# Query and key projections in two row tiles of 64 rows; transposed values in the main bank

**Profile.** The page is one execution under the profiler, slowest core; times in us unless marked ns, Lnnn a source line. Parts: engine busy times, 40 slices in busy tenths (PEclk is TensorE's granted clock), DMA queues, the critical chain, the costliest instruction groups (busy, mean ns, idle before and its releaser), DMA issues.

```text
span 269.3 us, 5225 instructions
## 1 busy us (share of the span) xinstructions
PE 249.4 (93%) x2040; PEld 222.6 (83%) x2040; DVE 183.6 (68%) x405; ACT 136.1 (51%) x265; POOL 127.7 (47%) x132
## 2 busy tenths in 40 slices
PE   2999959897999996999589999999999999999995
PEld 2788747796999995888478989989899899998995
DVE  0357859999969899979985657984953634552421
ACT  1007622876668855788326434422744564753500
POOL 3297899996132191699993000001930992530000
PEclk9999979999999999999979999999999999999999
DMA  6962724414000031112432000000130153000011
GB/s 208 401 200 97 268 80 116 158 41 120 2 0 1 2 104 54 39 43 78 121 113 83 0 2 0 0 2 0 54 104 0 39 167 109 0 2 0 0 41 40
DMA packets 13208, 19.49 MB, mean 72 GB/s; under 512 B 1136, under 2 KB 8448, under 8 KB 13184
## 3 DMA queue, kind: packets, MB, share of 16 engines
q1 hardware_dynamic: 13184, 19.16, 22.0%
HBM read 18.11 MB, written 1.05 MB: 71 GB/s over the span
## 4 chain that ended last, share of the span: by engine, by line
PE 73%; DVE 17%; DMA 3%; POOL 3%; issue 2%; ACT 1%; SPq 0%; DVEq 0%; POOLq 0%; ACTq 0%
PE psum L352 70%; DVE nk L744 2%; DVE wmix L835 2%; DVE hid_l L841 2%; DVE ks L780 1%; DMA wtok_sb<-wtok_t 1%; DMA raw<-w 1%; POOL w2l L675 1%; DVE wmix L833 1%; POOL w2h L668 1%; DVE wterm L826 1%; DVE wterm L829 1%; DVE acc L866 1%; PE psum L391 1%; DVE nk L805 1%
## 5 line engine op out<-in xcount | busy, mean ns | idle before, releaser
L841 DVE TENSOR_TENSOR hid_l<-hid,hid_h 128x512 fp32r<-128x512 f32 (+1 forms) x80 | 60.1, 770 | 35.7 <-ACT hid L617 35.5
L616 ACT ACTIVATE hid_h<-psum,keep_sb 128x512 fp32r<-128x512 f32 (+1 forms) x80 | 48.4, 605 | 66.6 <-PE psum L352 54.6
L352 PE MATMUL psum<-w2h,hid_h 128*128 128x256 f32 x256 | 73.2, 286 | 0.0
L352 PE MATMUL psum<-w2l,hid_h 128*128 128x256 f32 x256 | 72.5, 283 | 0.0
L352 PE MATMUL psum<-w2h,hid_l 128*128 128x256 f32 x256 | 72.5, 283 | 0.0
L352 PE MATMUL psum<-x2t_h,w1h 128*128 128x512 f32 (+1 forms) x160 | 58.6, 366 | 2.3 <-DVE x2t_l L811 1.1
L352 PE MATMUL psum<-x2t_l,w1h 128*128 128x512 f32 (+1 forms) x160 | 56.4, 353 | 0.0
L352 PE MATMUL psum<-x2t_h,w1l 128*128 128x512 f32 (+1 forms) x160 | 55.9, 350 | 0.0
L352 PEld LDWEIGHTS psum<-w2h,hid_h 128*128 128x128 f32 x256 | 49.1, 192 | 2.3
L352 PEld LDWEIGHTS psum<-w2l,hid_h 128*128 128x128 f32 x256 | 49.1, 192 | 1.8
L352 PEld LDWEIGHTS psum<-w2h,hid_l 128*128 128x128 f32 x256 | 49.0, 191 | 0.0
(11 more groups left out here) (87 smaller groups left out, 281.7 us busy)
## 6 DMA issues: line engine op xcount, KB each, us to landing
raw<-w SPq DMA_DIRECT2D x48, 256.0 KB, 2.8
xt<-x_t SPq DMA_DIRECT2D x8, 384.0 KB, 4.6
out<-acc SPq DMA_DIRECT2D x8, 128.0 KB, 2.2
wtok_sb<-wtok_t SPq DMA_DIRECT2D x2, 384.0 KB, 4.6
b_sb<-b_rows SPq DMA_DIRECT2D x1, 512.0 KB, 3.6
keep_sb<-keep SPq DMA_DIRECT2D x1, 482.5 KB, 6.3
acc<-setup SPq DMA_DIRECT2D x1, 416.0 KB, 6.4
hid<-setup SPq DMA_DIRECT2D x1, 128.0 KB, 6.2
```

The costliest lines, as they stand in the source:

```text
L352: return pe.matmul(o, a, b, start=first, stop=last, skip_group_check=not group)
L616: act.activation(hid_h[:, fc, 0:width], ps, ACT.Relu, bias=b1)
L841: dve.tensor_tensor(hid_l[:, fc, 0:width], hid[:, k % HR, 0:width], hid_h[:, fc, 0:width].bitcast(F32), ALU.subtract).then_inc(hidl_ready, 1)
```

**Old kernel.**

- time, median of 3 runs: 272.98 us (272.92 to 274.35)
- the profiled execution's own time; its span: 271.33 us; 269.3 us
- mean granted TensorE clock, share of full speed: 0.987
- TensorE busy, of the span: 249.4 us (93%)
- VectorE busy: 183.6 us (68%)
- ScalarE busy: 136.1 us (51%)
- shares of the chain that ended last: TensorE 73%, VectorE 17%, DMA 3%, GpSimd 3%

**Reference program.**

```python
def _L0_attn_ref(x, W_DQ, W_UQ, W_DKV, W_UKV, W_QR, W_KR, W_O, q_norm_w, k_norm_w):
    ...                                             # t = 512, d = 256, 16 heads of 16
    xh = x.reshape(b, t, H, HD).transpose(0, 2, 1, 3)
    q_c = jnp.einsum('bhtl,dl->bhtd', jnp.einsum('bhtd,ld->bhtl', xh, W_DQ), W_UQ)
    q_c_norm = _rms_norm(q_c, q_norm_w)
    ...
    kv = jnp.einsum('bhtl,dl->bhtd', jnp.einsum('bhtd,ld->bhtl', xh, W_DKV), W_UKV)
    k_c, v_c = (kv[..., :HD], kv[..., HD:])
    k_c_norm = _rms_norm(k_c, k_norm_w)
    ...
    scores = jnp.einsum('bhqd,bhkd->bhqk', q, k) * scale
    attn = jax.nn.softmax(scores + causal, axis=-1)
    ...
h = _L0_tok_ref(x, ...)                             # 64 images of 16 tokens, 256 features
h = h + _L0_attn_ref(_layernorm(h), ...)
h = h + _L0_ffn_ref(_layernorm(h), ...)             # 4 experts of 1024, routed per token
```

**Patch.** The block-diagonal weights have no element between the first 64 and the last 64 features of a chunk. The queries and keys of a chunk now come from two products with 64 rows (features) and 128 moving columns each (64 of queries, 64 of keys), one for each half of the features, where there was one with 128 rows and 256 moving columns. The first half's results go to the first 256 columns of the main bank, the second half's to those of the side bank. The transposed values move to columns 256 to 511 of the main bank.

`squares` reads both banks. `norm_qk` normalises in four operations, one for each bank and for keys and queries, where it had two. `values` waits for `sq_ready` (the squares of its group) instead of `proj_done` (its projections). The fixed orders of the engines stay as they are.

```diff
+        def both_banks(g):
+            m = (0, 2, 4, 6, 4, 6, 4, 6)[g]
+            return psum[:, m:m + 2, 0:D]
...
                 for c in range(NC_):
-                    mm(main_bank(g)[:, c * 2 * P:(c + 1) * 2 * P], hnt[:, g % 4, c, :],
-                       wbd[:, 0:2, :].rearrange("p a b -> p (a b)"), True, True)
+                    for half, b in enumerate((main_bank(g), side_bank(g))):
+                        rows = slice(half * P // 2, (half + 1) * P // 2)
+                        mm(b[:, c * P:(c + 1) * P], hnt[rows, g % 4, c, :], wbd[rows, 0:2, rows], True, True)
                 for c in range(NC_):
-                    r = mm(side_bank(g)[:, c * P:(c + 1) * P], wbd[:, 3, :], hnt[:, g % 4, c, :], True, True)
+                    r = mm(main_bank(g)[:, D + c * P:D + (c + 1) * P], wbd[:, 3, :], hnt[:, g % 4, c, :], True, True)
                 r.then_inc(proj_done, 1)
...
             def squares(g):
                 act.wait_ge(proj_done, g + 1)
-                act.activation(nk[:, g % 4, :, :].rearrange("p a (c f) -> p c a f", c=NC_),
-                               main_bank(g).rearrange("p (c a f) -> p c a f", c=NC_, a=2),
-                               ACT.Square).then_inc(sq_ready, 1)
+                act.activation(nk[:, g % 4, :, :], both_banks(g), ACT.Square).then_inc(sq_ready, 1)
...
             def values(g):
-                dve.wait_ge(proj_done, g + 1)
+                dve.wait_ge(sq_ready, g + 1)
                 if g >= 2:
                     dve.wait_ge(v_ready, g - 1)
-                dve.transpose(vt[:, g % 2, :, :], side_bank(g)[:, 0:D].rearrange("p (c t) -> p c t", c=NC_)).then_inc(vt_ready, 1)
+                dve.transpose(vt[:, g % 2, :, :], main_bank(g)[:, D:2 * D].rearrange("p (c t) -> p c t", c=NC_)).then_inc(vt_ready, 1)
...
-                dve.tensor_tensor(kn, ps[:, :, 1], rb[:, :, 1], ALU.mult).then_inc(kn_ready, 1)
-                dve.tensor_tensor(qn, ps[:, :, 0], rb[:, :, 0], ALU.mult)
+                for r in range(2):
+                    k = dve.tensor_tensor(kn[:, :, r], ps[:, :, r, 1], rb[:, :, r, 1], ALU.mult)
+                k.then_inc(kn_ready, 1)
+                for r in range(2):
+                    dve.tensor_tensor(qn[:, :, r], ps[:, :, r, 0], rb[:, :, r, 0], ALU.mult)
```

More of the change, by code:

```diff
@@ L48 @@
 FREE_FROM = 6
+SP_ORDER = """
+"""
 PE_ORDER = """
@@ L764, in norm_qk @@
                 link(dve.reciprocal(rinv[:, gg, :], rinv[:, gg, :]))
[L765 to L769, removed]
-                dve.tensor_tensor(kn, ps[:, :, 1], rb[:, :, 1], ALU.mult).then_inc(kn_ready, 1)
-                dve.tensor_tensor(qn, ps[:, :, 0], rb[:, :, 0], ALU.mult)
+                rb = rinv[:, gg, :].rearrange("p (r c a h) -> p c r a h", r=2, c=NC_, a=2).unsqueeze(5).to_broadcast(
+                    [P, NC_, 2, 2, HC // 2, HD])
+                qn = normed[:, gg, :].rearrange("p (c r h d) -> p c r h d", c=NC_, r=2, d=HD)
+                kn = kbuf[:, gg, :].rearrange("p (c r h d) -> p c r h d", c=NC_, r=2, d=HD)
+                ps = both_banks(g).rearrange("p r (c a h d) -> p c r a h d", c=NC_, a=2, d=HD)
+                for r in range(2):
[3 more added lines that the diff above has]
+                    dve.tensor_tensor(qn[:, :, r], ps[:, :, r, 0], rb[:, :, r, 0], ALU.mult)
                 dve.wait_ge(kn_ready, g + 1)
```

**Effect.** New time over old: 1.015, so slower.

The changed kernel takes 277.44 us (median of 12 runs, 274.60 to 279.52) against 272.95 us (12 runs, 271.18 to 275.44): ratio 1.015, 95% interval 1.0108 to 1.0192. It is slower by 4.5 us by the medians of all runs, and by about 4.1 us by the ratio, which leaves out the slow executions of either kernel. The traced execution took 276.97 us with a span of 275.2 us.

What follows compares the result with a forecast made beforehand. With attention the limit passes between TensorE and VectorE, and TensorE bounds the rest from 136 us. Stands 3.7 + short operations 0.2 - row tiles 1.0 = 2.9 us, taken as 2.4: 275.4 us, range 272.9 to 277.6.

Steps and rivals of the forecast that it cites:

- The direction: Whole kernel: slower by over 0.5% given chance 0.75, within 0.5% 0.15, faster by over 0.5% 0.10.
- the main cause: VectorE's transposition of the values must wait for ScalarE's squares while the orders stay; 3.7 us net for groups 6 and 7.
- The stands: VectorE before the values: 3.8 us for group 7, 1.15 us more for group 6.
- Their net cost: VectorE, groups 6 and 7: 3.8 + 1.15 - 1.3 = 3.7 us of delay.
- 1.3 us of gaps: VectorE's existing gaps there, about 1.3 us, would absorb a part of its waits for the squares.
- the gain from the row tiles: TensorE's query and key products: overlap saves at most 0.43 us a group, 1 us on the path before groups 6 and 7.
- The short operations: VectorE's normalisation: two added half-size operations, estimated 0.2 us a group, on the path for group 7.
- The allowance for GpSimd: VectorE's slow small operations after 126 us may meet less GpSimd work when later; 2.9 us of loss taken as 2.4.

**Why the prediction was right, and where its terms were off.**

The forecast was 275.4 us, slower, in a range of 272.9 to 277.6 us. The measured 277.44 us lies inside, with 0.2 us to spare: 2.4 us of loss were forecast, 4.1 to 4.5 came. The direction and the main cause were right; that the range held was close.

- **The main cause was named and is shown.** The transposition of the values must wait for the squares, the orders stay, and VectorE stands in front of work that others need. Moving the values of groups 6 and 7 in VectorE's order, and nothing else, brought the changed kernel from 277.44 to 272.80 us. Putting the new wait alone into the kernel before brought that from 273.06 to 278.12 us.
- **The stands were sized well.** The prediction read 3.8 us for group 7 and 1.15 us for group 6 from the start of the values and the end of the squares in the old trace. The trace after has 3.57 and 1.11 us.
- **Their net cost was a little less.** The prediction gave 3.7 us, after 1.3 us of gaps. In the traces the stretch around groups 6 and 7 is 3.1 us longer with the stands than without (31.14 against 28.02 us), of which group 7 is 2.97. Group 6's stand almost vanishes in the traces. Most of it was absorbed at the next operation: VectorE's subtraction behind the values took 0.38 us after the stand (116.72, with GpSimd's subtractions done at 116.38), where it had taken 1.15 us (112.81) while GpSimd was busy with subtractions until 113.67. The times put more on group 6: with the values of group 7 alone moved the kernel took 274.90 us, 2.1 us above that with both moved. Its share is not settled.
- **The step that failed is the gain from the row tiles, 1.0 us on the path.** The prediction let two row tiles overlap for up to 0.43 us a group and counted 1.0 us of that on the path. With the values moved as above, the kernel took 272.77 us with the products given all 128 rows again and 272.80 us with row tiles, so the gain is zero within about 1 us. TensorE's rows are finer: from the product ahead of groups 4 and 5 to the first behind them it was 2.66 us before, is 2.61 with row tiles, 0.05 us less for two groups, and 2.71 with the short products given all 128 rows. The products themselves do go faster, 0.65 us a group where four long ones took 0.87. But the steps into and out of them took much of it back: from full-height products to row tiles it is 0.64 us from start to start where it was 0.44, and from the last values to the feed-forward products behind them 0.47 us where full rows had 0.36. The Trainium skill says in "TensorEngine Tiling (Array Packing)", Key Properties, that changing the tiling mode drains TensorE; the trace agrees, with these 0.2 us.
- **The short operations were sized about right.** The prediction gave 0.2 us a group. The four take 0.80 us where two took 0.67. With the values moved, the stretch around groups 6 and 7 is 0.26 us longer than before in all (28.02 against 27.76 us); the row tiles and the moved values are in that too.
- **The allowance for GpSimd, 0.5 us, came to little.** The forecast took 0.5 us off because VectorE's small operations after 126 us might meet less GpSimd work when they come later. The routing weights did take less: 6.8 us (133.09 to 139.87) where they took 7.6 (126.12 to 133.76). But VectorE stood 0.56 and 0.82 us for ScalarE just ahead of them, and from the keys of group 6 to those of group 7 it is 13.01 us (127.47 to 140.48) where it was 13.17.
- **Not explained: about 1 us.** In the traces the stretch around groups 6 and 7 grew by 3.4 us in all (27.76 to 31.14 us), of the 4.1 to 4.5 measured. The trace puts 2.3 us more into the stretch from 32 to 48 us, where TensorE's clock had fallen to the 1.2 GHz level (granted clock 0.50) ahead of the products that VectorE waits for, and VectorE's additions then met GpSimd's work; but the kernel with both values moved, whose median equals that of before, shows it in both its traces too. That part of the loss arose there, where the prediction did not look, is possible and not settled.

Why must the values wait at all? They moved to a bank that ScalarE's squares read, and without a wait both engines would read it at the same time. The Trainium skill states in "PSUM — Partial Sum Buffer", PSUM bank collisions raise a hardware error, that two engines may not access one bank in the same partitions at once. No run here shows that, since none left the wait out.

**What to carry to other kernels.**

When a layout change makes a step wait for another engine's step, read both engines' fixed orders at that place: the stand is the end of the new releaser less the old start, and everything queued behind it moves too. Move the step behind work that doesn't need it, up to the place where the engine would wait for the same releaser anyway; here that recovered 4.6 us of the median (277.44 to 272.80 us) with two entries of an order. Before splitting products into row tiles, count the seams: between full-height products, 0.22 us of gain a group met nearly as much loss at the steps into and out of the row tiles.

**What the runs showed of the hardware.**

Two row tiles of 64 rows did not halve the time: eight products of 128 columns went in 0.65 us, 0.08 us each, against 0.89 us, 0.11 each, with all 128 rows.

A VectorE addition of two SBUF operands of 128x256 took 1.30 to 1.48 us instead of 0.42 when a GpSimd subtraction of 1.26 us had started just before it. The Trainium skill, "SBUF — State Buffer", SBUF: two separate sides, describes an exclusive lock that such operations share; the trace agrees, since the addition ended 0.28 us after GpSimd's work (41.60 against 41.32 us).

The stand of VectorE also cost TensorE its clock for a while. The windows of the changed kernel (us from the start, length, busy us of TensorE, of its weight loads, of VectorE, ScalarE and GpSimd, each with its number of instructions, then granted clock and DMA) show TensorE nearly idle at full clock, then busy at half, the 1.2 GHz level:

```profile
123.00:125.40 2.40, 0.14 (x1) 0.00 (x0) 2.37 (x9) 1.26 (x2) 1.99 (x2) 1.00 0.00 0
125.50:128.80 3.30, 3.30 (x13) 3.01 (x14) 2.44 (x4) 1.04 (x3) 3.30 (x4) 0.50 0.00 0
```

With the values of groups 6 and 7 taken later the clock stays whole there:

```profile
125.50:128.80 3.30, 3.30 (x20) 2.85 (x19) 3.05 (x9) 2.51 (x5) 3.30 (x4) 1.00 0.00 0
```

In every trace it falls once more later, behind the wait for the keys of group 7. So the two kernels that stand for the squares of group 7, the changed one and the one before with the wait alone, have one such stretch more than the others.
